# Linear attention with an ffn gate on eight cores: products on 64 rows grouped in the step list, low-rank factors moved to 64 rows

## The diff under test

The step list is reordered so that products on 64 rows follow each other where the order allows it: in blocks 3 to 6 `gd 0` comes right behind the first half of the scores, and `qkv` and `gd 1` right behind the second half; in block 1 `qkv` alone comes behind the second half. In the second chunk `qkv` follows the second half of the scores (blocks 2 to 6). In blocks 2 to 4 the F units stand between O's and K's instead of between K's and V's, so that the F units' `low_rank` products come right behind scores or `qkv`. The last block has an order of its own. The low-rank factors are held on rows 0 to 63 and 64 to 127 (4 of 32 rows held the rank before, 4 of 64 now, the others zero), and the first gate product and the low-rank input share one tile, TD, with the row halves in both orders. Steps for the input's statistics and transposes and for `no`, `nt`, `y` move a few places.

```diff
@@ -77,41 +77,50 @@
 
 def block_steps(b, fill):
     g, h, t = 2 * b, 2 * b + 1, 2 * b + 4
     n = len(fill)
     at = {i: [] for i in range(-1, n)}
     at[-1] += [("t1", b + 1), ("s", g, 0)]
     if b <= 2:
 
-        at[0] += [("nt", g - 1)]
-    at[0] += [("s", g, 1), ("kt", g)]
-    if b <= 2:
+        at[0] += [("nt", g - 1), ("s", g, 1)] + [("qkv", g)] * (b == 1) + [("kt", g)]
         at[1] += [("y", g - 1)]
-        at[2] += [("qkv", g), ("sv", g), ("kvm", g), ("ost", g), ("kvd", g + 1)]
-        at[3] += [("gd", b, 0)]
-        at[4] += [("gd", b, 1)]
+        at[3] += [("gd", b, 0), ("xst", t), ("xst", t + 1)]
+        at[4] += [("gd", b, 1), ("xn", t), ("xn", t + 1)]
     else:
-        at[1] += [("gd", b, 0)]
-        at[2] += [("qkv", g), ("sv", g), ("kvm", g), ("ost", g), ("kvd", g + 1), ("gd", b, 1)]
+        at[-1] += [("gd", b, 0)]
+        at[0] += [("s", g, 1), ("qkv", g), ("gd", b, 1), ("kt", g)]
+    at[2] += [("qkv", g)] * (b == 2) + [("sv", g), ("kvm", g), ("ost", g), ("kvd", g + 1)]
     at[5] += [("no", g)]
-    at[7] += [("nt", g), ("s", h, 0)]
-    at[8] += [("s", h, 1), ("kt", h), ("y", g)]
-    at[9] += [("qkv", h), ("sv", h), ("kvm", h), ("ost", h), ("kvd", h + 1)]
-    if b <= 2:
-        at[3] += [("xst", t), ("xst", t + 1)]
-        at[4] += [("xn", t), ("xn", t + 1)]
+    at[6 if n > 12 else 7] += [("nt", g)]
+    at[7] += [("s", h, 0)]
+    if n > 12:
+        at[8] += [("y", g)]
+    if n == 20:
+        at[9] += [("s", h, 1), ("qkv", h)]
+        at[10] += [("kt", h)]
+        at[11] += [("sv", h), ("kvm", h), ("ost", h), ("kvd", h + 1)]
+        at[14] += [("no", h)]
+        at[16] += [("nt", h)]
+        at[18] += [("y", h)]
+    elif n == 16:
+        at[8] += [("s", h, 1), ("qkv", h), ("kt", h)]
+        at[9] += [("sv", h), ("kvm", h), ("ost", h), ("kvd", h + 1)]
+        at[11] += [("no", h)]
+        at[12] += [("nt", h)]
+        at[14] += [("y", h)]
+    else:
+        at[8] += [("s", h, 1), ("kt", h), ("y", g)]
+        at[9] += [("qkv", h), ("sv", h), ("kvm", h), ("ost", h), ("kvd", h + 1)]
+        at[11] += [("no", h)]
     if t < NTILE:
-        at[6] += [("xt", t)]
-        at[9 if b <= 2 else 8] += [("xt", t + 1)]
+        at[(None, 6, 11, 4, 4, 4)[b]] += [("xt", t)]
+        at[(None, 9, 13, 12, 12, 12)[b]] += [("xt", t + 1)]
     if b >= 2 and t + 2 < NTILE:
-        at[n - 2] += [("xst", t + 2), ("xst", t + 3)]
-        at[n - 1] += [("xn", t + 2), ("xn", t + 3)]
-    if b == 1:
-        at[n - 1] += [("no", h)]
-    else:
-        at[n - 6 if n == 20 else 11] += [("no", h)]
-        at[n - 4] += [("nt", h)]
-        at[n - 2] += [("y", h)]
+        at[12] += [("xst", t + 2)]
+        at[13] += [("xst", t + 3), ("xn", t + 2)]
+        at[14] += [("xn", t + 3)]
     at[n - 1] += [("qh", g + 2), ("qh", h + 2)]
     s = list(at[-1])
     for i, u in enumerate(fill):
@@ -167,16 +176,16 @@
           ("no", 1), ("qh", 2), ("qh", 3)]
     s += block_steps(1, four("V", 2) + four("O", 0) + four("F", 2))
     for b in range(2, NB - 3):
-        s += block_steps(b, four("Q", b + 1) + four("O", b - 1) + four("K", b + 1) + four("F", b + 1)
+        s += block_steps(b, four("Q", b + 1) + four("O", b - 1) + four("F", b + 1) + four("K", b + 1)
                          + four("V", b + 1))
     for b in range(NB - 3, NB - 1):
         s += block_steps(b, four("Q", b + 1) + four("O", b - 1) + four("K", b + 1) + four("V", b + 1))
 
     b = NB - 1
     g, h = 2 * b, 2 * b + 1
-    s += [("s", g, 0), ("F", b - 1, 0), ("s", g, 1), ("kt", g), ("F", b - 1, 1),
-          ("gd", b, 0), ("qkv", g), ("sv", g), ("kvm", g), ("ost", g), ("F", b - 1, 2), ("gd", b, 1),
-          ("s", h, 0), ("F", b - 1, 3), ("s", h, 1), ("O", b - 1, 0), ("no", g), ("O", b - 1, 1),
+    s += [("s", g, 0), ("F", b - 1, 0), ("s", g, 1), ("qkv", g), ("kt", g), ("F", b - 1, 1),
+          ("sv", g), ("ost", g), ("gd", b, 0), ("s", h, 0), ("F", b - 1, 2), ("F", b - 1, 3),
+          ("s", h, 1), ("gd", b, 1), ("kvm", g), ("O", b - 1, 0), ("no", g), ("O", b - 1, 1),
           ("qkv", h), ("sv", h), ("ost", h), ("O", b - 1, 2), ("nt", g), ("O", b - 1, 3), ("F", b, 0),
           ("y", g), ("no", h), ("F", b, 1), ("F", b, 2), ("nt", h), ("F", b, 3), ("y", h),
           ("OL", 0, 0), ("OL", 0, 1), ("OL", 1, 0), ("OL", 1, 1)]
@@ -239,8 +248,8 @@
     LAMCB = mk("LAMCB", [128, 512], BF16)
     IDB = mk("IDB", [128, 128], BF16)
     WARM = mk("WARM", [128, 1], BF16)
-    T1 = [mk(f"T1{i}", [128, 256], BF16) for i in range(2)]
-    D4 = [mk(f"D4{i}", [128, 256], BF16) for i in range(2)]
+
+    TD = [mk(f"TD{i}", [128, 512], BF16) for i in range(2)]
     U4 = mk("U4", [128, 1024], BF16)
     COLS = mk("COLS", [128, 48], F32)
     HALF = mk("HALF", [128, 16], F32)
...
@@ -603,15 +612,15 @@
                                func=AF.Copy).then_inc(s_ua, 1)
             elif kind == "lu":
                 act.wait_ge(*summed(st))
-                act.activation(out=U4[64:128, st[1] * 512:(st[1] + 1) * 512],
-                               in_=bank(st)[64:128, :], func=AF.Copy).then_inc(s_ua, 1)
+                act.activation(out=U4[:, st[1] * 512:(st[1] + 1) * 512],
+                               in_=bank(st)[:], func=AF.Copy).then_inc(s_ua, 1)
             elif kind == "t1":
                 b = st[1]
                 act.wait_ge(*summed(st))
-                act.activation(out=D4[b % 2][64:128, :], in_=bank(st)[64:128, 0:256], func=AF.Copy)
+                act.activation(out=TD[b % 2][:, 0:256], in_=bank(st)[:, 0:256], func=AF.Copy)
                 for r in range(2):
-                    ins = act.activation(out=T1[b % 2][64 * r:64 * r + 64, :],
-                                         in_=bank(st)[0:64, 0:256], func=AF.Copy)
+                    ins = act.activation(out=TD[b % 2][64 - 64 * r:128 - 64 * r, 256:512],
+                                         in_=bank(st)[64 * r:64 * r + 64, 0:256], func=AF.Copy)
                 ins.then_inc(s_ua, 1)
             elif kind == "gd":
                 b, d = st[1], st[2]
@@ -676,10 +685,10 @@
                 for r, out in ((0, bank0), (1, bank1)):
                     oc = 2 * (u + r) + j
                     mm = pe.matmul(out[:, j * 256:(j + 1) * 256],
-                                   U4[64 + 32 * r:96 + 32 * r, oc * 128:(oc + 1) * 128],
-                                   D4[b % 2][64 + 32 * r:96 + 32 * r, :],
+                                   U4[64 * r:64 * r + 64, oc * 128:(oc + 1) * 128],
+                                   TD[b % 2][64 * r:64 * r + 64, 256 - 256 * r:512 - 256 * r],
                                    start=(j == 0 and not last), stop=(j == 1 and last),
-                                   tile_position=(64 + 32 * r, 0))
+                                   tile_position=(64 * r, 0))
                     if j == 1 and last:
                         mm.then_inc(s_u, 1)
 
@@ -754,8 +763,8 @@
             elif kind == "lu":
                 h = st[1]
                 pe.wait_ge(*bank_free(st))
-                pe.matmul(bank(st)[64:128, :], UAUXB[:, E:E + 64], UAUXB[:, h * 512:(h + 1) * 512],
-                          start=True, stop=True, tile_position=(0, 64)).then_inc(s_u, 1)
+                pe.matmul(bank(st)[:], UAUXB[:, E:E + 128], UAUXB[:, h * 512:(h + 1) * 512],
+                          start=True, stop=True).then_inc(s_u, 1)
             elif kind == "t1":
                 b = st[1]
                 pe.wait_ge(*bank_free(st))
@@ -775,11 +784,11 @@
                 pe.wait_ge(*EMPTIED[("t1", b)])
                 for i in range(2):
                     m0 = pe.matmul(bank(u0)[:, i * 256:(i + 1) * 256],
-                                   WG2[0:64, (2 * d + i) * 128:(2 * d + i + 1) * 128], T1[b % 2][0:64, :],
+                                   WG2[0:64, (2 * d + i) * 128:(2 * d + i + 1) * 128], TD[b % 2][0:64, 0:256],
                                    start=(i == 0), stop=(i == 1), tile_position=(0, 0))
                     m1 = pe.matmul(bank(u1)[:, i * 256:(i + 1) * 256],
                                    WG2[64:128, (2 * d + i) * 128:(2 * d + i + 1) * 128],
-                                   T1[b % 2][64:128, :],
+                                   TD[b % 2][64:128, 256:512],
                                    start=(i == 0), stop=(i == 1), tile_position=(64, 0))
                 m0.then_inc(s_u, 1)
                 m1.then_inc(s_u, 1)
...
```

More of the change, by code:

```diff
@@ L196, in build @@
     ddaux = nc.dram_tensor("daux", [100, E + 64], F32, kind="ExternalInput").ap()
-    duaux = nc.dram_tensor("uauxt", [50, E + 64], F32, kind="ExternalInput").ap()
+    duaux = nc.dram_tensor("uauxt", [50, E + 128], F32, kind="ExternalInput").ap()
     dmaskt = nc.dram_tensor("maskt", [128, H * CH], BF16, kind="ExternalInput").ap()
@@ L259, in build @@
     DAUXB = mk("DAUXB", [100, 1088], BF16, at=off["YT"])
-    UAUXB = mk("UAUXB", [50, 1088], BF16, at=off["SAB"])
+    UAUXB = mk("UAUXB", [50, 1152], BF16, at=off["SAB"])
```

(10 more changed lines are left out.)

## The computation

```python
xn = layernorm(x)                                   # x: 8 x 2048 x 1024
q, k, v = silu(xn @ Wq), silu(xn @ Wk), silu(xn @ Wv)   # 16 heads of 64
# per head and chunk of 128 tokens, state kv (64 x 64) carried over the chunks:
scores = (q_i @ k_i.T) * mask                       # mask: lower triangle with decay
o  = scores @ v_i + lam_q * (q_i @ kv)
kv = lam_c * kv + (k_i * lam_k).T @ v_i
o  = layernorm(o) * gamma + beta                    # over the 1024 features
gate = sigmoid(xn @ Wg1 @ Wg2)                      # 1024 -> 64 -> 1024
s  = (o * gate) @ Wo
f  = silu(xn @ W.T + b + xn @ (up_aux @ lora_up @ lora_down @ down_aux).T)   # rank 4
y  = x + s * f
```

## Baseline

| | |
|---|---|
| median of 3 runs | 386.59 us (385.24 to 408.29) |
| the profiled execution | 385.14 us |
| its span, slowest core (range over cores) | 383.6 us (381.8 to 383.6) |
| mean granted TensorE clock of the cores | 0.996 to 1.0 |
| PE busy | 367.5 us (96%), 4082 matmuls |
| PEld busy | 286.0 us (75%) |
| ScalarE, VectorE, GpSimd busy | 190.4, 161.9, 145.5 us (50, 42, 38%) |
| chain that ended last | PE 74%, DMA 13%, issue 4%, POOL 4%, DVE 3% |

### Its profile

The page is one execution under the profiler, slowest core; times in us unless marked ns, Lnnn a source line. Parts: engine busy times, 40 slices in busy tenths (PEclk is TensorE's granted clock), DMA queues, the critical chain, the costliest instruction groups (busy, mean ns, idle before and its releaser), DMA issues.

```text
span 383.6 us, 10720 instructions; the slowest of 8 cores (381.8 to 383.6 us)
## 1 busy us (share of the span) xinstructions
PE 367.5 (96%) x4082; PEld 286.0 (75%) x4082; DVE 161.9 (42%) x226; ACT 190.4 (50%) x383; POOL 145.5 (38%) x191
## 2 busy tenths in 40 slices
PE   6789999999998999999999999999999999998995
PEld 6578786666757887885888768886788578857885
DVE  2600004025467548733448053651447144525534
ACT  1215444643665474547444655537445743464470
POOL 3736134262448245380072503452051606251512
PEclk9999999999999999999999999999999999999998
DMA  7999998999204411611215030420304101100113
GB/s 172 189 166 168 148 205 152 169 236 210 101 2 134 148 54 54 223 56 31 81 57 167 0 111 2 141 84 0 111 25 143 56 2 57 57 0 2 58 55 112
DMA packets 16513, 37.77 MB, mean 98 GB/s; under 512 B 2874, under 2 KB 5050, under 8 KB 16464
## 3 DMA queue, kind: packets, MB, share of 16 engines
q1 hardware_dynamic: 9312, 26.01, 21.3%
q0 software_dynamic: 7152, 11.08, 19.1%
HBM read 39.77 MB, written 8.39 MB: 126 GB/s over the span
## 4 chain that ended last, share of the span: by engine, by line
PE 74%; DMA 13%; issue 4%; POOL 4%; DVE 3%; ACT 1%; DVEq 0%; POOLq 0%; ACTq 0%
PE pr L806 41%; PE pr L817 11%; DMA WF<-wt 7%; PE pr L669 5%; DMA WQ<-wq 3%; PE ps L847 3%; PE po L875 2%; DMA WK<-wk 2%; PE pr L889 1%; PE pr L830 1%; PE po L863 1%; PE pr L766 1%; POOL RING L969 1%; PE pr L678 1%; PE pr L777 1%
## 5 line engine op out<-in xcount | busy, mean ns | idle before, releaser
L932 POOL TENSOR_SCALAR VEO<-MVO 128x1 f32<-128x1 f32 x16 | 4.4, 277 | 151.1 <-DVE MVO L458 151.1
L497 DVE TENSOR_TENSOR SAB<-ps,MASKT 128x1024 bf16<-128x1024 f32 x32 | 39.2, 1224 | 45.9 <-PE ps L847 45.8
L658 ACT ACTIVATE UN<-pr,HALF 128x128 bf16<-128x128 bf16 x128 | 46.6, 476 | 16.1 <-PE pr L669 16.1
L806 PE MATMUL pr<-YT,WO 128*128 128x256 bf16 x448 | 51.9, 273 | 0.6 <-DVE SG L538 0.6
L817 PE MATMUL pr<-WV,XNT 128*128 128x512 bf16 x224 | 51.2, 379 | 0.0
L806 PEld LDWEIGHTS pr<-YT,WO 128*128 128x128 bf16 x448 | 43.0, 98 | 6.8 <-issue 1.9
L806 PE MATMUL pr<-XNT,WQ 128*128 128x256 bf16 x384 | 45.8, 273 | 0.0
L806 PE MATMUL pr<-XNT,WK 128*128 128x256 bf16 x384 | 45.0, 273 | 0.0
L806 PE MATMUL pr<-XNT,WF 128*128 128x256 bf16 x384 | 44.7, 273 | 0.0
L526 DVE SCALAR_TENSOR_TENSOR YT<-TH,UN 128x1024 bf16<-128x1024 f32 (+1 forms) x17 | 20.4, 1201 | 56.7 <-ACT UN L658 56.7
L806 PEld LDWEIGHTS pr<-XNT,WQ 128*128 128x128 bf16 x384 | 36.2, 98 | 7.0 <-issue 1.9
(11 more groups left out here) (111 smaller groups left out, 521.9 us busy)
## 6 DMA issues: line engine op xcount, KB each, us to landing
RING<-x SPq DMA_DIRECT2D x16, 512.0 KB, 7.6
RING<-xt SPq DMA_DIRECT2D x16, 512.0 KB, 4.6
y<-RING SPq DMA_DIRECT2D x14, 512.0 KB, 3.6
WQ<-wq POOLq DMA_DIRECT2D x8, 256.0 KB, 8.8
WK<-wk POOLq DMA_DIRECT2D x8, 256.0 KB, 9.0
WF<-wt POOLq DMA_DIRECT2D x8, 256.0 KB, 14.4
WV<-wv POOLq DMA_DIRECT2D x8, 256.0 KB, 10.9
WO<-wo POOLq DMA_DIRECT2D x8, 256.0 KB, 13.8
```

The source lines that it names most:

```text
L497: dve.tensor_tensor(out=SAB[:, w * 1024:(w + 1) * 1024], in0=PS[:], in1=MASKT[:, w * 1024:(w + 1) * 1024], op=ALU.mult).then_inc(s_mk, 1)
L658: ins = act.activation(out=UN[:, f * 128:(f + 1) * 128], in_=bank16(st)[:, f * 128:(f + 1) * 128], func=AF.Identity, bias=HALF[:, 8 + f:9 ...
L806: mm = pe.matmul(bank(st)[:, j * 256:(j + 1) * 256], WS[w][:, k * 1024 + oc * 128:k * 1024 + (oc + 1) * 128], src[:, k * 256:(k + 1) * 256 ...
```

## Forecast, written ahead of the run

TensorE, busy 96% of the span, was taken as the bound. 26 visits saved at 0.23 us make 6.0 us; allowing about 1 us for new waits takes 5 us off 386: 381.0 us, range 377.5 to 385.5.

## On the chip

New time over old: 0.9891, so faster.

The changed kernel takes 381.29 us (median of 4 runs, 380.74 to 381.81) where the kernel before takes 385.91 us (median of 4 runs). The ratio is 0.9891 with a 95% interval of 0.9851 to 0.9931: 1.1% shorter, clear of noise, but within 2%. In a few runs the cores of one die show a lower granted TensorE clock (0.85 in one run) and take far longer; the ratios leave these runs out, the medians are over all runs. The profiled execution took 380.78 us, its slowest core a span of 379.2 us (383.6 before).

What follows compares the result with a forecast made beforehand.

Steps and rivals of the forecast that it cites:

- 26 visits: Visits falling away as 64-row products touch: 1 in block 1, 3 in block 2, others through the last; 6.0 us at 0.23 us.
- new waits: On TensorE, an allowance of about 1 us for new waits on banks, set against the gain.
- going into a 64-row stretch: On TensorE, sixteen full matmuls take 1.86 us ahead of scores, 1.74 us ahead of a 128-row group: about 0.12 us.
- coming out: On TensorE, half of the scores takes 0.33 us until the next unit, where side-by-side pairs need 0.22 us: about 0.11 us.
- lower case: On TensorE, only the cost of going into 64-row products is saved at the 26 visits: 3.1 us.
- O's banks: A low-rank product's 1.0 us wait for these may go or return, since F directly follows O in three blocks.
- The way to the other side: Earlier gates and q times state wait about 1.5 us in each of seven blocks, eating the gain; ends near 391 us.

## Looking back

### Why the prediction was right

The forecast was 381.0 us with a range of 377.5 to 385.5 us; the kernel takes 381.29 us (ratio to before 0.9891, 0.9851 to 0.9931). The mechanism was the forecast one: TensorE sets the time, no product is taken away, and what falls away is the price of going over between 128-row and 64-row products. The forecast took 26 visits (stretches of 64-row products) fewer at 0.23 us each, 6.0 us, less about 1 us for new waits. That the sum came so close is partly luck, as the waits show below.

**The main cause: TensorE changes its tile shape 50 times less from block 1 to the last block's end (101 instead of 151 times), and a change costs it 0.106 us.** A shape is the part of the array that a product stands on: all 128 rows, 64 rows, 32 rows, or half the columns for the state's sum. Block 3 has 23 changes between consecutive products before and 12 after, with the same products, and takes 44.55 and 43.38 us. When the joined products were split again with 128-row products that the kernel has anyway, everything else kept, the time went back to 384.5 us (ratio to before 0.9963, 0.9947 to 0.9979). In the trace the price is plain: scores with a full unit (sixteen 128-row matmuls) behind them take 0.33 us, with 64-row products behind them 0.23 us, and a full unit ahead of scores takes 1.85 us instead of 1.74. The weight loads sit idle for 0.21 us where a chain of 64-row products begins and where it ends; inside the chain they do not. The Trainium skill's page "TensorEngine Tiling (Array Packing)", section Key Properties, says that changing the tiling mode, not just the tile, drains TensorE. The trace agrees: going from one group of 64-row products to the next, whose matmuls take turns on the two row halves, has no such cost.

**The price.** The forecast took 0.12 us for going into a 64-row stretch and 0.11 us for coming out, 0.23 us a visit; two changes measured 0.21 us. Its lower case, that only going in is saved (3.1 us in all), did not come: the 0.10 us on the way out are gone at 25 of the 30 joints in the trace (places where two groups of 64-row products touch). The others are two joints in block 1 with a wait in them, one each in blocks 5 and 6, where scores take 0.34 us ahead of q times state, and one in the last block, where scores take 0.50 us ahead of a low-rank product.

**The count.** The forecast's 26 visits at 0.23 us make 6.0 us. Counting changes of shape is better: 50 fewer, at 0.106 us 5.3 us. The count of visits was off in both directions. A visit that began right behind the state's sum (a 128x64 tile) saves one change, not two, since leaving the state's sum has to be paid anyway; that is so for the gate's second half in blocks 3 to 6. In the kernel before, the state's sum took 0.38 us ahead of the gate's product and 0.37 us ahead of a full unit. And a 32-row product beside a 64-row one had been taken as one visit, while it changes the shape between them: with the low-rank factors put back on 32 rows, scores ahead of them took 0.33 us again instead of 0.23, and block 4 43.59 us instead of 43.38. The price was taken from block 3; block 4, with as many changes less, lost the same 1.17 us.

**The new waits.** The forecast allowed about 1 us for them without saying where. As a balance that came true: the changes are worth 5.3 us, and the windows from block 1 on lost 4.24 us. But about 2 us of new delays and 1.2 us of old waits that went make up most of this balance, and the forecast had named none of them. The largest delay is block 1's q times state, moved up behind the scores: it waits 0.96 us there for GpSimd's scaled q, so block 1 became 0.93 us slower. With that one step put back, block 1 took 32.07 us as before the change, and the kernel 380.34 us (ratio to before 0.9861, 0.9846 to 0.9875). Smaller delays, with no releaser in the profile, stand in blocks 5 and 6 (0.45 us gained in block 5, where 7 changes would give 0.74) and in the last block, where a wait of 0.3 us for ScalarE is new too. Against them, a wait of 1.0 us of a low-rank product for VectorE's pass over the state has gone from the last block, and one of 0.2 us of scores for VectorE from block 2, where the second half of those scores now stands one unit later. That these moves are the reason was not tested.

**F behind O.** The forecast left open whether a low-rank product would wait for O's banks in three more blocks, where the ffn's units (F) now follow the output projection's (O). It did not: the one wait of 1.0 us is the old one, in block 1, in both traces. With F put back between K and V the kernel took 382.28 us, 1.0 us more, for 10 shape changes more and with no wait gone or added in those blocks: the move pays by the joints that it allows.

**The way to the other side** was that gates and q times state, asked for earlier, would wait for ScalarE's stores and the previous chunk's y, about 1.5 us in each of seven blocks. A long wait at a product asked for earlier came in one block of seven, 0.96 us, and it was for GpSimd's scaled q.

### What to carry to other kernels

Where TensorE sets the time and small products with few rows stand between full ones, count the changes of tile shape between consecutive products and read the price of one from the timeline (here about 0.11 us: 1.85 us for sixteen matmuls ahead of a 64-row product against 1.74 us for sixteen ahead of a full one). Put products of one shape next to each other, and bring small ones to the same row count, but only where each operand is ready at the new place: one joint here cost 0.9 us because its operand came later, about as much as nine saved changes give.

### What the runs showed of the hardware beyond that

Going from 64 rows to 32 rows cost the same 0.10 us as going from 64 to 128, although both shapes split the rows (scores 0.33 us ahead of 32 rows, 0.23 us ahead of 64). Holding rank-4 factors in 64 rows instead of 32 cost no streaming time: four low-rank products take 0.32 us until the next unit in both forms (198.98 to 199.30 us with 32 rows, 198.64 to 198.96 us with 64).
